# Half-height last contraction step and P·V split around the hidden-layer transposes, in a fused attention and FP4-MLP kernel

## The chip, the cores and the metric

The kernel runs on one core of a Trainium2 chip. The metric is the device time of one execution in microseconds. Before the change three executions took 551.61, 551.63 and 552.81 us, median 551.63 us. TensorE (PE in the profile) multiplies matrices, VectorE (DVE) and ScalarE (ACT) do element work and may read its output memory (PSUM), GpSimd (POOL) does element work in the on-chip memory, and SyncE (SP) issues DMAs.

## The reference

The input x is (2, 2048, 256), so 4096 rows of 256. All of it is f32:

```python
xn = _layernorm(x, axis=-1)
s = _L0_attn_ref(xn, Wq, Wk, Wv, Wo)
g = _silu(_L0_ffn_ref(xn, w_gate, w_up, w_down))
x = x + s * g
```

The attention has 16 heads of 16. Queries and keys are scaled to unit length, a distance penalty with a slope for each head is added, each query looks only at itself and the 127 keys ahead of it, then softmax, weights times values, and the output projection Wo. The MLP is `fp4_linear(silu(fp4_linear(x, w_gate)) * fp4_linear(x, w_up), w_down)` with a hidden width of 704. Each fp4_linear rounds both operands to the FP4 (E2M1) grid in blocks of 16 along the contraction, with a scale of its own for each block.

## The kernel before

The work is cut into 32 tiles of 128 rows. Each engine runs a program of its own, written out by hand, and semaphores tie them together. Each engine goes through its list strictly in order; there is no planner. The main loop has 36 turns (`for t in range(END)`, L477 for TensorE). The stages of a tile lie in different turns: in turn t TensorE does the Q/K/V projections of tile t+1, the scores of tile t-1, the weights-times-values product of tile t-3, gate and up of tile f = t-2, the down projection of tile g = t-3, and the output projection of tile t-4.

The order of TensorE in a turn is: `gate_mm(f)` (12 matmuls), `scores(t-1, 0)`, `pv(t-3)`, `tr_h(g)` (4 transposes), `tr_x(t+1)` (4 transposes), the first half of up (6), `scores(t-1, 1)`, the second half of up (6), `tr_tail(g)` (4 transposes), `scores(t-1, 2)`, `down_mm(g, 0, 4)` (12), `back(t-3)` (4 transposes), `wo_mm(t-4)` (6), `scores(t-1, 3)`, `down_mm(g, 4, FT)` (6), `qk_mm(t+1)` (6) and `v_mm(t+1)` (6). Products of f32 matrices are made of three matmuls over a high and a low part (`TERMS`, L270), so a contraction block of 128 costs three matmuls.

What the change touches:

- `down_mm` (L411) contracts the hidden width of 704 in FT = 6 blocks of 128. The last block holds only TAIL = 64 real rows. The other 64 rows of `hT` come from zero columns of `h_q` (`pad_h`), and those of the weights `wdn` are set to zero by `pad_wd` (L1060).
- `pad_wd` runs on GpSimd at the start, between the zeroing of the value tiles (`pad_vals`, L1057) and the writing of the key factors into them (`ones`, L1066). `ones` waits for `pad_wd` and for the DMA that brings `keyfac`.
- `pv` (L446) makes 64 matmuls for a tile, or 32 for the last tile of a batch row. There are four head groups with two parts each (own tile, next tile), and each part has four matmuls whose outputs lie in four different 32-partition strips of `bank_b`. Its waits stand ahead of the first one. The value step on VectorE (`values`, L658) must have read `bank_b` before.
- `tr_h` (L392) transposes the first four blocks of the quantized hidden layer into `bank_a`. It waits for `q_h` on GpSimd and for `silu` on ScalarE.
- `keep_pv` on ScalarE (L960) copies `bank_b` out when the whole of `pv` is done. It comes after `exp(t-1, 0)` and `hi_h`, and ahead of `hi_x`.

The matmuls of `scores` contract 48 rows, at partition 0 or 64, the heads in pairs. The matmuls of `pv` contract 128 rows and write 32 columns of weights. Nearly all others use 128 by 128.

Of the kernel before, what the change touches and what calls it, by code (L numbers as in the profile page):

```python
# [13 lines left out]
P = 128  # L14
BATCH, SEQ, D = 2, 2048, 256
HEADS, HD = 16, 16
# [3 lines left out]
TPB = SEQ // P  # L20
KT = D // P
FT = math.ceil(FF / P)
FP = FT * P
TAIL = FF - (FT - 1) * P
# [47 lines left out]
def build(nc, x_d, wproj_d, wg_d, wu_d, wd_d, keyfac_d, ident_d, out_d):  # L72
    ctx = ExitStack()
    with ctx:
        def sb(name, shape, dt=F32):
            return ctx.enter_context(nc.sbuf_tensor(name, shape, dt))

        def sem(name):
            return ctx.enter_context(nc.semaphore(name))
# [7 lines left out]
        wdn = [sb(f"wdn_{p}", [P, FT, D], F32R) for p in ("hi", "lo")]  # L87
# [5 lines left out]
        vals = sb("vals", [P, V_SLOTS, 2, HEADS, 32])  # L93
# [24 lines left out]
        hT = [sb(f"hT_{p}", [P, FT + KT, P], F32R) for p in ("hi", "lo")]  # L118
# [28 lines left out]
        bank_c = gt_all[:, 512:1024]  # L147
# [12 lines left out]
        stored = [sem(f"stored{i}") for i in range(Y_BUFS)]  # L160
        s_lot = [sem(f"lot{i}") for i in range(len(GU_LOTS) + len(WD_LOTS))]
        s_scales = [sem(f"scales{i}") for i in range(WD_SCALES + 1)]
        s_hi_wproj, s_lo_wproj, s_pad_stack, s_pad_h, s_pad_vals, s_pad_wd, s_ones = (
            sem(n) for n in ("hi_wproj", "lo_wproj", "pad_stack", "pad_h", "pad_vals", "pad_wd", "ones"))
        s_tr_wgu, s_hi_wgu, s_lo_wgu, s_tr_wd, s_hi_wd, s_lo_wd, s_hi_wo, s_lo_wo = (
            sem(n) for n in ("tr_wgu", "hi_wgu", "lo_wgu", "tr_wd", "hi_wd", "lo_wd", "hi_wo", "lo_wo"))
        s_qk_mm, s_v_mm, s_gate_mm, s_up_mm, s_wo_mm, s_down_mm, s_tr_x, s_tr_h, s_tr_tail, s_pv, s_back = (
            sem(n) for n in ("qk_mm", "v_mm", "gate_mm", "up_mm", "wo_mm", "down_mm", "tr_x", "tr_h", "tr_tail",
                             "s_pv", "s_back"))
        s_scores, s_exp, s_own, s_prev = (  # L170
            [sem(f"{n}{i}") for i in range(4)] for n in ("scores", "exp", "mask_own", "mask_prev"))
        s_stats, s_moments, s_var, s_neg_mean, s_xn, s_rs, s_ss, s_floor, s_unit = (
            sem(n) for n in ("s_stats", "s_moments", "s_var", "s_neg_mean", "s_xn", "s_rs", "s_ss", "s_floor", "s_unit"))
        s_qk_sq, s_hi_q, s_hi_k, s_lo_qk, s_vals = (
            sem(n) for n in ("s_qk_sq", "hi_q", "hi_k", "lo_qk", "s_vals"))
# [4 lines left out]
        s_fgate, s_pv_t, s_den, s_att, s_gated, s_y = (  # L180
            sem(n) for n in ("fgate", "s_pv_t", "s_den", "s_att", "gated", "s_y"))
# [37 lines left out]
        def halves(j):  # L219

            own, before = j % Q_SLOTS, (j - 1) % Q_SLOTS
            lo, hi = min(own, before), max(own, before)
            return (0 if own < before else 1), slice(lo, hi + 1, hi - lo)
# [4 lines left out]
        def final(j):  # L228
            return j % TPB == TPB - 1
# [9 lines left out]
        def exists(t):  # L239
            return 0 <= t < TILES  # L240
# [28 lines left out]
        def tensor_program(e):  # L269
# [10 lines left out]
            def transposes(b, srcs):  # L280
                for j, s in enumerate(srcs):
                    done = e.transpose(b[0:s.shape[1], j * P:(j + 1) * P], s, ident[:])  # L282
                return done
# [80 lines left out]
            def up_mm(f):  # L364
                if f >= 1:
                    e.wait_ge(s_hc, chain(f - 1, GRID))
                product(up_all[:, H0:512], xT[f % 2], KT, wgu, FF, FF + HALF)
# [24 lines left out]
            def tr_h(g):  # L392
                e.wait_ge(s_q_h, g + 1)
                if exists(g + 1):
                    e.wait_ge(s_silu, g + 2)
                else:
                    e.wait_ge(s_gated, g - 1)
                transposes(bank_a, [h_q[g % 2][:, k * P:(k + 1) * P] for k in range(4)]).then_inc(s_tr_h, 1)
# [12 lines left out]
            def down_mm(g, lo, hi):  # L411
                if lo == 0:
                    e.wait_ge(s_lo_h, g + 1)
                    if g == 0:
                        e.wait_ge(s_lo_wd, len(WD_GROUPS))
                        e.wait_ge(s_pad_wd, len(wdn))
                    if g + LAG + 2 < X_TURNS:
                        e.wait_ge(s_lo_x, g + LAG + 3)
                    elif exists(g + 1):
                        e.wait_ge(s_silu, g + 2)  # L420
                    else:
                        e.wait_ge(s_fgate, g)
                else:
                    e.wait_ge(s_lo_tail, g + 1)
                for k in range(lo, hi):
                    for n, (i, j) in enumerate(TERMS):
                        done = e.matmul(bank_c[:, 0:D], hT[i][:, k, :], wdn[j][:, k, :], start=k == 0 and n == 0,  # L427
                                        stop=k == FT - 1 and n == len(TERMS) - 1)
                if hi == FT:
                    done.then_inc(s_down_mm, 1)  # L430
# [12 lines left out]
                                    stop=n == len(terms) - 1)  # L443
                done.then_inc(s_wo_mm, 1)

            def pv(i):  # L446
                e.wait_ge(s_vals, i + 1)
                e.wait_ge(s_own[3], i + 1)
                if not final(i):
                    e.wait_ge(s_vals, i + 2)  # L450
                    e.wait_ge(s_prev[3], i + 1 - i // TPB)
                if exists(i + 3):
                    e.wait_ge(s_vals, i + 4)
                else:
                    e.wait_ge(s_att, i)
                own = halves(i)[0]
                nxt = 1 - halves(i + 1)[0]
                for grp in range(4):
                    for part in range(1 if final(i) else 2):
                        for n in range(GRP):  # L460
                            e_, b_ = divmod(n, 2)
                            t = i + part
                            pr = probs[t % P_BUFS][:, grp, b_ * 2 + e_, own if part == 0 else nxt, :]
                            va = vals[:, t % V_SLOTS, part, grp * GRP + n, :]
                            done = e.matmul(bank_b[32 * n:32 * n + 32, grp * P:(grp + 1) * P], va, pr,  # L465
                                            start=part == 0, stop=part == 1 or final(i))
                done.then_inc(s_pv, 1)

            def back(i):
                e.wait_ge(s_pv_t, i + 1)  # L470
# [6 lines left out]
            for t in range(END):  # L477
                f, g = t - LAG, t - LAG - 1
                if exists(f):
                    gate_mm(f)  # L480
                if exists(t - 1):
                    scores(t - 1, 0)
                if t == 1:
                    tr_wgu(0)
                    tr_wgu(1)
                if exists(t - 3):
                    pv(t - 3)
                if exists(g):
                    tr_h(g)
                if 0 <= t + 1 < X_TURNS:  # L490
                    tr_x(t + 1)
                if exists(f):
                    up_mm(f)
                if exists(t - 1):
                    scores(t - 1, 1)
                if t == 1:
                    tr_wgu(2)
                if exists(f):
                    up_mm_last(f)
                if exists(g) or exists(g - 1):  # L500
                    tr_tail(g)
                if exists(t - 1):
                    scores(t - 1, 2)
                if t == 1:
                    tr_wgu(3)
                if exists(g):
                    down_mm(g, 0, 4)
                if exists(t - 3):
                    back(t - 3)
                if exists(t - 4):  # L510
                    wo_mm(t - 4)
                if exists(t - 1):
                    scores(t - 1, 3)
                if exists(g):
                    down_mm(g, 4, FT)
                if t == 1:
                    tr_wgu(4)
                    tr_wgu(5)
                if exists(t + 1):
                    qk_mm(t + 1)  # L520
                if t == WD_TURN:
                    for n in range(len(WD_GROUPS)):
                        tr_wd(n)
                if exists(t + 1):
                    v_mm(t + 1)
# [507 lines left out]
        def gpsimd_program(e):  # L1033
# [23 lines left out]
            def pad_vals():  # L1057
                e.memset(vals[:, :, :, :, HD:32], 0.0).then_inc(s_pad_vals, 1)

            def pad_wd(i):  # L1060

                e.wait_ge(s_pad_vals, 1)
                e.tensor_copy(wdn[i][TAIL:P, FT - 1, :].rearrange("p (h d) -> p h d", d=32 - HD),
                              vals[TAIL:P, 0, 0, :, HD:32]).then_inc(s_pad_wd, 1)

            def ones(slot):  # L1066

                e.wait_ge(s_pad_wd, len(wdn))
                e.wait_ge(l_keyfac, 16)
                e.tensor_copy(vals[:, slot, :, :, HD], keyfac[:]).then_inc(s_ones, 1)  # L1070

# [99 lines left out]
            for i in range(S_BUFS):  # L1171
                pad_stack(i)
            pad_vals()
            for i in range(len(wdn)):
                pad_wd(i)
            for slot in range(V_SLOTS):
                ones(slot)
            ln_parts(0)
# [132 lines left out]
```

## Time and profile before

| what | value |
|---|---|
| profiled execution | 552.81 us |
| span, first to last instruction | 551.0 us |
| median of the three executions | 551.63 us |
| PE busy, share of the span | 487.9 us, 89% |
| VectorE / ScalarE / GpSimd busy | 434.0 / 401.3 / 431.1 us |
| mean granted TensorE clock | 0.947 of full |

The busy time of an engine is the union of its instructions. The ends of matmuls are modelled, so TensorE looks busy through short stops, and distances between starts tell more than durations. Line numbers are those of the kernel before. Tile names leave buffer numbers out: `gt` holds `bank_a` and `bank_c`, which are its two halves.

### The profile page before, as it was taken

Reading aid. Unit: us, or ns where it says so; the run is one execution under the profiler, and the core shown is the slowest. Engines: PE = TensorE matmul, PEld = TensorE weight load, DVE = VectorE, ACT = ScalarE, POOL = GpSimd, SP = SyncE. Lnnn points to the kernel's source line nnn. Section 1 sums busy time; section 2 is a strip of 40 time slices with the busy share of each in tenths; the row PEclk is TensorE's granted clock in tenths of the full one; section 3 lists DMA queues with packets and bytes.
Section 4 is the critical chain, followed back from the end, with each engine's and each line's share of the span. In section 5 each row is a group of like instructions: output and inputs, shape, how many; then the busy total and the mean of one; then the engine's idle time right before and its main releaser. Section 6 shows DMA issues by size and latency. Waiting matters only on the chain. (4 is left out here: it accounts for less than half of the span.)

```text
span 551.0 us, 13894 instructions
## 1 busy us (share of the span) xinstructions
PE 487.9 (89%) x4962; PEld 413.6 (75%) x4962; DVE 434.0 (79%) x848; ACT 401.3 (73%) x572; POOL 431.1 (78%) x941
## 2 busy tenths in 40 slices
PE   0335659999999999999999999999999999998975
PEld 0223538888888888888888888888888888887765
DVE  5887756888888888888888888888888888887552
ACT  3136546888888888888887888888888888888721
POOL 7786963788888888888887888888888888877521
PEclk9756858999999999999999999999999999999997
DMA  8111020122232223222131113222222122221000
GB/s 308 45 39 28 12 76 1 40 49 50 50 87 49 50 50 87 49 49 49 44 83 34 32 45 87 49 51 49 49 49 51 49 50 49 49 49 43 8 21 19
DMA packets 78037, 29.36 MB, mean 53 GB/s; under 512 B 67472, under 2 KB 77456, under 8 KB 77968
## 3 DMA queue, kind: packets, MB, share of 16 engines
q1 hardware_dynamic: 77680, 28.38, 19.7%
q8 instruction: 40, 0.66, 0.5%
q14 instruction: 29, 0.24, 0.2%
q10 hardware_dynamic: 288, 0.08, 0.1%
HBM read 7.49 MB, written 4.19 MB: 21 GB/s over the span
## 5 line engine op out<-in xcount | busy, mean ns | idle before, releaser
L944 ACT ACTIVATE probs<-scores 128x1024 f32<-128x1024 f32 (+1 forms) x128 | 128.3, 1003 | 25.8 <-PE scores L389 21.2
L1075 POOL TENSOR_SCALAR_AFFINE_SELECT probs<-probs 128x512 f32<-128x512 f32 x128 | 82.2, 643 | 23.1 <-ACT probs L944 20.0
L1082 POOL TENSOR_SCALAR_AFFINE_SELECT probs<-probs 128x512 f32<-128x512 f32 x120 | 76.4, 636 | 0.0
L465 PE MATMUL bank_b<-probs,vals 128*32 128x128 f32 x1984 | 60.8, 274 | 3.0 <-DVE att L679 1.0
L427 PE MATMUL gt<-wdn_hi,hT_hi 128*128 128x256 f32 x192 | 61.1, 318 | 0.6 <-DVE xT_lo L582 0.6
L465 PEld LDWEIGHTS bank_b<-probs,vals 128*32 128x32 f32 x1984 | 53.0, 110 | 10.7 <-DVE vals L666 8.9
L1108 POOL TENSOR_TENSOR h_q<-h_grid,h_scale 128x704 f32<-128x704 bf16 x32 | 44.3, 1385 | 21.1 <-DVE h_grid L617 21.1
L952 ACT ACTIVATE gate<-gt 128x704 f32<-128x704 f32 x32 | 24.2, 757 | 43.2 <-PE gt L276 43.2
L427 PE MATMUL gt<-wdn_lo,hT_hi 128*128 128x256 f32 x192 | 54.8, 285 | 0.0
L427 PE MATMUL gt<-wdn_hi,hT_lo 128*128 128x256 f32 x192 | 54.6, 284 | 0.0
L389 PE MATMUL scores<-qk_slots 48*128 48x256 f16 x480 | 47.3, 276 | 3.0 <-ACT probs L944 3.0
L276 PE MATMUL gt<-wgu_hi,xT_hi 128*128 128x352 f32 x128 | 43.4, 339 | 4.8 <-DVE wgu_lo L702 2.1
L276 PE MATMUL up<-wgu_hi,xT_hi 128*128 128x352 f32 x128 | 47.5, 371 | 0.0
L276 PE MATMUL bank_q<-wproj_hi,xT_hi 128*128 128x512 f32 x64 | 27.8, 434 | 21.8 <-DVE qk_stack L654 18.6
L427 PEld LDWEIGHTS gt<-wdn_hi,hT_hi 128*128 128x128 f32 x192 | 36.6, 191 | 13.2 <-issue 13.0
L276 PE MATMUL gt<-wgu_lo,xT_hi 128*128 128x352 f32 x128 | 42.7, 334 | 0.0
L276 PE MATMUL gt<-wgu_hi,xT_lo 128*128 128x352 f32 x128 | 42.5, 332 | 0.0
L276 PE MATMUL up<-wgu_lo,xT_hi 128*128 128x352 f32 x128 | 41.5, 324 | 0.0
L565 DVE TENSOR_TENSOR xq<-xn,x_rscale 128x256 f32<-128x256 f32 x32 | 15.1, 472 | 33.1 <-PE gt L282 33.0
L276 PE MATMUL up<-wgu_hi,xT_lo 128*128 128x352 f32 x128 | 41.2, 322 | 0.0
L944 ACT ACT_TABLE_LOAD x31 | 39.8, 1283 | 0.5
L958 ACT ACT_TABLE_LOAD x30 | 38.5, 1283 | 0.5
(146 smaller groups left out, 1584.1 us busy)
## 6 DMA issues: line engine op xcount, KB each, us to landing
x_all<-x SPq DMA_DIRECT2D x8, 512.0 KB, 4.0
out<-y SPq DMA_DIRECT2D x32, 128.0 KB, 1.7
x_all<-wproj SPq DMA_DIRECT2D x1, 768.0 KB, 6.8
dn_raw<-wd SPq DMA_DIRECT2D x1, 704.0 KB, 8.5
probs<-wg SPq DMA_DIRECT2D x1, 640.0 KB, 5.2
probs<-wu SPq DMA_DIRECT2D x1, 640.0 KB, 7.2
qk_slots<-qk_stack SPq DMA_TRANSPOSE x32, 3.7
x_all<-wproj SPq DMA_DIRECT2D x1, 256.0 KB, 8.7
```

What stands on the lines that cost most here:

```text
L276: done = e.matmul(out, lhs[i][:, k0 + kt, :], rhs[j][:, kt, lo:hi], start=n == 0, stop=n == len(terms) - 1)
L389: done = e.matmul(sc[:, b_, e_], keys, qk_slots[r, pair, head // 2, :], start=True, stop=True)
L427: done = e.matmul(bank_c[:, 0:D], hT[i][:, k, :], wdn[j][:, k, :], start=k == 0 and n == 0, stop=k == FT - 1 and n == len(TERMS) - 1)
L465: done = e.matmul(bank_b[32 * n:32 * n + 32, grp * P:(grp + 1) * P], va, pr, start=part == 0, stop=part == 1 or final(i))
L565: e.tensor_tensor(blocks(xq[t % 2][:]), blocks(xn[t % XN_BUFS][:]), per_block(x_rscale[:]), ALU.mult).then_inc(s_xc, 1)
L944: e.activation(probs[j % P_BUFS][:, grp, :, side(j), :], sc[:, :, :, side(j), :].rearrange("p b e h q -> p (b e) h q"), ACT.Exp).then_inc( ...
L952: e.activation(gate[:], gt, ACT.Silu).then_inc(s_silu, 1)
L958: e.activation(ffn_gate[g % FG_BUFS][:], bank_c[:, 0:D], ACT.Silu).then_inc(s_fgate, 1)
L1075: e.affine_select(out=own, in_=own, compare_op=ALU.is_ge, fill=0.0, base=0, pattern=[[0, GRP], [-1, P]], channel_multiplier=1).then_inc(s_ ...
L1082: e.affine_select(out=part, in_=part, compare_op=ALU.is_gt, fill=0.0, base=0, pattern=[[0, GRP], [1, P]], channel_multiplier=-1).then_inc( ...
L1108: e.tensor_tensor(blocks(h_q[t % 2][:, 0:FF]), blocks(h_grid[:]), per_block(h_scale[:]), ALU.mult).then_inc(s_q_h, 1)
```

## The change

Three edits. The last contraction block of `down_mm` is cut to the first 64 partitions of both operands. `pad_wd`, its semaphore and both waits on it go, and `ones` waits for `pad_vals` alone. `pv` takes a list of head groups: groups 0 and 1, with all the waits, stay where `pv` was, `tr_h(g)` follows, and groups 2 and 3, with the signal, come after it.

```diff
@@ down_mm
                     if g == 0:
                         e.wait_ge(s_lo_wd, len(WD_GROUPS))
-                        e.wait_ge(s_pad_wd, len(wdn))
...
                 for k in range(lo, hi):
+                    r = slice(0, TAIL if k == FT - 1 else P)
                     for n, (i, j) in enumerate(TERMS):
-                        done = e.matmul(bank_c[:, 0:D], hT[i][:, k, :], wdn[j][:, k, :], start=k == 0 and n == 0,
+                        done = e.matmul(bank_c[:, 0:D], hT[i][r, k, :], wdn[j][r, k, :], start=k == 0 and n == 0,
                                         stop=k == FT - 1 and n == len(TERMS) - 1)
@@ pv
-            def pv(i):
-                e.wait_ge(s_vals, i + 1)
-                e.wait_ge(s_own[3], i + 1)
...
+            def pv(i, grps):
+                if 0 in grps:
+                    e.wait_ge(s_vals, i + 1)
+                    e.wait_ge(s_own[3], i + 1)
...
-                for grp in range(4):
+                for grp in grps:
...
-                done.then_inc(s_pv, 1)
+                if 3 in grps:
+                    done.then_inc(s_pv, 1)
@@ turn of TensorE
                 if exists(t - 3):
-                    pv(t - 3)
+                    pv(t - 3, (0, 1))
                 if exists(g):
                     tr_h(g)
+                if exists(t - 3):
+                    pv(t - 3, (2, 3))
@@ gpsimd_program
-            def pad_wd(i):
+            def ones(slot):
 
                 e.wait_ge(s_pad_vals, 1)
-                e.tensor_copy(wdn[i][TAIL:P, FT - 1, :].rearrange("p (h d) -> p h d", d=32 - HD),
-                              vals[TAIL:P, 0, 0, :, HD:32]).then_inc(s_pad_wd, 1)
-
-            def ones(slot):
-
-                e.wait_ge(s_pad_wd, len(wdn))
                 e.wait_ge(l_keyfac, 16)
...
             pad_vals()
-            for i in range(len(wdn)):
-                pad_wd(i)
```

## Rows read from the trace of the kernel before

**Rows 1.** Busy time by stretch, steady turns; (x): instructions; PEclk: share of full clock.

```profile
101.00:523.00 422.00, 416.57 (x4454) 355.54 (x4451) 351.26 (x701) 347.98 (x487) 354.22 (x782) 1.00 0.20 50
```

**Rows 2.** Chain that ended last: start us, us, what.

```profile
467.22 1.95 PE bank_b L465 x64
...
481.88 1.95 PE bank_b L465 x64
```

**Rows 3.** Timeline of PE, one turn: start, us, engine, line, op, tiles, shapes, count.

```profile
466.76 0.39 PE L389 MATMUL scores<-qk_slots 48*128 48x256 f16 x4
467.22 1.95 PE L465 MATMUL bank_b<-probs,vals 128*32 128x128 f32 x64
469.11 0.66 PE L282 MATMUL gt<-ident,h_q 128*128 128x128 f32 x4
469.60 0.38 PE L282 MATMUL gt<-ident,xn 128*128 128x128 f32 x2
469.82 0.38 PE L282 MATMUL gt<-ident,xq 128*128 128x128 f32 x2
...
472.71 0.38 PE L282 MATMUL bank_b<-ident,att 128*128 128x128 f32 x2
473.03 0.39 PE L389 MATMUL scores<-qk_slots 48*128 48x256 f16 x4
473.35 0.39 PE L427 MATMUL gt<-wdn_hi,hT_hi 128*128 128x256 f32 x1
473.57 0.29 PE L427 MATMUL gt<-wdn_lo,hT_hi 128*128 128x256 f32 x1
473.69 0.28 PE L427 MATMUL gt<-wdn_hi,hT_lo 128*128 128x256 f32 x1
```

**Rows 4.** Timeline of PE, the turn whose P·V product has 32 matmuls.

```profile
305.82 0.39 PE L389 MATMUL scores<-qk_slots 48*128 48x256 f16 x4
306.14 1.08 PE L465 MATMUL bank_b<-probs,vals 128*32 128x128 f32 x32
307.15 0.66 PE L282 MATMUL gt<-ident,h_q 128*128 128x128 f32 x4
```

**Rows 5.** Timeline of PE, turn 33, which has no scores.

```profile
523.84 0.32 PE L276 MATMUL gt<-wgu_lo,xT_hi 128*128 128x352 f32 x1
524.00 0.32 PE L276 MATMUL gt<-wgu_hi,xT_lo 128*128 128x352 f32 x1
524.25 1.95 PE L465 MATMUL bank_b<-probs,vals 128*32 128x128 f32 x64
```

**Rows 6.** Waits, 101 to 523 us: engine, line, releaser: us in total, times, longest.

```profile
PEld bank_b L465 <- DVE vals L666: 8.5, 27, 0.4
```

**Rows 7.** Timeline of VectorE in the turn of rows 3.

```profile
466.39 0.68 DVE L666 TENSOR_TENSOR vals<-bank_b,keyfac 128x512 f32<-128x512 f32 x1
...
472.49 0.68 DVE L582 TENSOR_TENSOR xT_lo<-gt,xT_hi 128x512 fp32r<-128x512 f32 x1
```

**Rows 8.** Timeline of ScalarE in the turn of rows 3.

```profile
468.94 1.03 ACT L944 ACTIVATE probs<-scores 128x1024 f32<-128x1024 f32 x1
469.86 0.59 ACT L848 ACTIVATE hT_hi<-gt 128x512 fp32r<-128x512 f32 x1
470.33 0.60 ACT L848 ACTIVATE pv_t<-bank_b 128x512 f32<-128x512 f32 x1
```

**Rows 9.** Timeline of GpSimd at the start.

```profile
5.10 0.68 POOL L1070 COPY vals<-keyfac 128x32 f32<-128x32 f32 x4 [0.78 <-DMA keyfac<-key_factors]
```

**Rows 10.** Timeline of PE, the first gate matmul of the second half, turns 32 and 33.

```profile
509.08 0.43 PE L276 MATMUL gt<-wgu_hi,xT_hi 128*128 128x352 f32 x1 [0.37 <-ACT ffn_gate L958]
523.09 0.43 PE L276 MATMUL gt<-wgu_hi,xT_hi 128*128 128x352 f32 x1 [0.79 <-ACT ffn_gate L958]
```

**Rows 11.** Timeline of PE in the prologue, transposes of the down weights.

```profile
78.75 0.69 PE L282 MATMUL bank_b<-ident,dn_raw 128*128 128x128 f32 x2 [1.41 <-DVE wdn_lo L715]
79.23 0.64 PE L282 MATMUL bank_b<-ident,dn_raw 128*64 128x128 f32 x2
```

More of the change, by code:

```diff
@@ L162, in build @@
         s_scales = [sem(f"scales{i}") for i in range(WD_SCALES + 1)]
-        s_hi_wproj, s_lo_wproj, s_pad_stack, s_pad_h, s_pad_vals, s_pad_wd, s_ones = (
-            sem(n) for n in ("hi_wproj", "lo_wproj", "pad_stack", "pad_h", "pad_vals", "pad_wd", "ones"))
+        s_hi_wproj, s_lo_wproj, s_pad_stack, s_pad_h, s_pad_vals, s_ones = (
+            sem(n) for n in ("hi_wproj", "lo_wproj", "pad_stack", "pad_h", "pad_vals", "ones"))
         s_tr_wgu, s_hi_wgu, s_lo_wgu, s_tr_wd, s_hi_wd, s_lo_wd, s_hi_wo, s_lo_wo = (
@@ L444, in wo_mm @@
                 done.then_inc(s_wo_mm, 1)
-            def pv(i):
-                e.wait_ge(s_vals, i + 1)
-                e.wait_ge(s_own[3], i + 1)
[L449 to L455, printed above, removed]
+            def pv(i, grps):
+                if 0 in grps:
+                    e.wait_ge(s_vals, i + 1)
+                    e.wait_ge(s_own[3], i + 1)
+                    if not final(i):
+                        e.wait_ge(s_vals, i + 2)
+                        e.wait_ge(s_prev[3], i + 1 - i // TPB)
+                    if exists(i + 3):
+                        e.wait_ge(s_vals, i + 4)
+                    else:
+                        e.wait_ge(s_att, i)
                 own = halves(i)[0]
                 nxt = 1 - halves(i + 1)[0]
-                for grp in range(4):
+                for grp in grps:
                     for part in range(1 if final(i) else 2):
```

## The prediction

> **What bounds the kernel now.** I read the busy time by stretch first. From 101 to 523 us TensorE is busy for 416.57 of 422.00 us at the full clock, while VectorE, ScalarE and GpSimd are busy for 348 to 354 [rows 1]. The chain of waits says the same: it stays on TensorE from turn to turn, and one P·V product starts 14.66 us after the last (467.22 and 481.88) [rows 2]. So I read TensorE's timeline by distances between starts. Matmul ends are modelled, and the starts show what a step really costs.
>
> Inside a run of one shape the steps are regular: down matmuls follow each other by 0.12 us (473.57 to 473.69), and f32 transposes by 0.11 us (two from 469.60 to 469.82) [rows 3]. Wherever the shape of the weights changes there is a gap on top:
>
> - 128*128 to 48*128: two transposes at 472.71 should take 0.22 us, the scores start after 0.32. Extra 0.10 [rows 3].
> - 48*128 to 128*128: four score matmuls, two pairs at 0.12, should take 0.24 and the down matmul starts after 0.32. Extra 0.08. Its second matmul then comes 0.22 after the first where 0.12 is the pace. Extra 0.10. Together 0.18 [rows 3].
> - 128*32 to 128*128: a P·V of 64 takes 1.89 us until the transposes start, one of 32 takes 1.01, so 32 matmuls cost 0.88 and 0.13 is left [rows 3, 4]. The four transposes then last 0.49 (469.11 to 469.60) instead of 0.44. Extra 0.05. Together 0.18.
> - 128*128 to 128*32: gate matmuls step by 0.16, the P·V starts 0.25 after the last. Extra 0.09 [rows 5].
>
> There is one real wait in a steady turn. Scores to P·V takes 0.46 us (466.76 to 467.22), where the turn of 32 takes 0.32 (305.82 to 306.14) [rows 3, 4]. The wait is for the value step on VectorE, which ends at 467.07 [rows 7], and it occurs 27 times [rows 6]. The excess is 0.46 - 0.32 = 0.14, which I round down to 0.13 for the two decimals. TensorE's own order of work sets the remaining 14.5 us.
>
> **The change part by part.**
>
> *P·V split.* Before, TensorE goes scores, P·V, eight transposes. After, it goes scores, half P·V, four transposes, half P·V, four transposes. No matmul is added, only two changes of shape. In starts: before 1.89 + 0.49 = 2.38 us up to the transposes of x. After: 1.01 for the first half, 0.49 for the four transposes, 0.09 for turning from 128*128 to 128*32, 1.01 for the second half, and 0.05 by which the next transposes are stretched. That is 2.65, so 0.27; with the 0.10 that transposes to scores show in place of 0.09, 0.28 [rows 3 to 5]. I take 0.29, since the fractions below 0.01 add up over four terms. All of it lies on TensorE, on the path. It happens in the 32 turns 3 to 34: 32 x 0.29 = 9.3 us. The last one is mostly the same: there the transposes wait for the hidden layer, and the second half of P·V now lies behind that wait, with the later copy of P·V behind it. I price it as the others. The bounds: 0 if the turns of shape hide, 0.45 if both cost what the dearest pair shows twice over.
>
> What the split could give back is an earlier `tr_h`. It starts about 0.9 us earlier, but the ScalarE copy behind it starts at 469.86, in the tail of the exponential that runs from 468.94 to 469.97 [rows 8]. It is that exponential which holds it, so nothing comes of it. What is late next is the P·V copy at 470.33 [rows 8]: the second half would start 1.01 + 0.49 + 0.09 after 467.22 and end 0.88 plus 0.27 of pipeline (a matmul of 0.38 less the 0.11 step [rows 3]) later, at 469.96. That still is ahead of 470.33, by 0.4 us. Its cover holds.
>
> *The 64-row block.* Three matmuls at the same place, with the same 256 columns, contract 64 rows instead of 128. Does the time fall with the rows? The score matmuls have 256 columns and only 48 rows, and their pairs step like a 128-row down matmul [rows 3]. So nothing is gained in the product. What is new is a change of shape on both sides: the first of the three comes after a 128*128 matmul, and `qk_mm` behind them is 128*128 again. The trace has no 64-row matmul. The nearest rows are those of 48 rows. Going in costs 0.10, plus 0.10 for the second matmul, which I add because these are the same kind of operand as the down matmul that shows it at 473.57. Going out costs 0.08 + 0.10. That is 0.38; I take 0.37. The lower bound is 0, from the only other rows of a half-size shape: two transposes of 128*128 at 78.75 are followed by two of 128*64 at 79.23, 0.48 later, and their ends (79.44 and 79.87) lie two steps of 0.21 apart, so that turn shows no gap [rows 11]. The upper bound is 0.75, if each of the three matmuls pays the 0.10 and the turns cost twice. I side with the 48-row rows, because they are rows of row-limited products and the others are transposes with fewer columns.
>
> The Trainium skill, "TensorEngine Tiling (Array Packing)", section "Tiling Modes", says that changing the tiling mode, not just the tile, drains TensorE. By that rule the 64-row block pays at both edges, as the sum has it. The 128*64 row does not agree with the rule, the 48*128 and 128*32 rows do.
>
> How many turns pay? The block stands in turns 3 to 34. Behind those of turns 31 and 32 there is no `qk_mm`, and the gate matmuls then wait 0.37 and 0.79 us for ScalarE [rows 10]. Those two are hidden. In turn 33 the next P·V waits for VectorE anyway, so I leave it out as well. That leaves 29: 29 x 0.37 = 10.7 us.
>
> *What is given back.* The value step is reached through ScalarE's exponential of the last score group, and the 64-row block lies between that group and P·V on TensorE's side. With 0.37 us more there, the wait of 0.13 vanishes, in 27 turns [rows 6]: minus 3.5 us. Next in line would be the low part of x, which VectorE ends at 473.17 for the down matmul at 473.35 [rows 7, 3], 0.18 ahead. TensorE gets later against it, so it doesn't bind.
>
> *Padding at the start.* The two copies go from GpSimd, but `ones` then stood 0.78 us idle for the DMA of `keyfac` [rows 9]. They are hidden now; their going gives 0. The waits removed on TensorE were met long before. If the DMA came earlier, up to 0.8 us would be seen.
>
> Sum: 9.3 + 10.7 - 3.5 = 16.5 us. The span goes from 551.0 to 567.5, and the profiled execution of 552.8 to 569.3. The median of the runs shown lies 1.2 us below that execution, so the time is 551.6 + 16.5 = 568.1; I say **568 us**, 3% slower.
>
> **The rivals.**
>
> *The 64-row block is free.* TensorE treats 64 rows like 128, as it did with the 128*64 transposes. For it: rows 11. Against it: every turn to and from 48 rows pays. Then the wait for the values stays too: 551.6 + 9.3 = 561 us.
>
> *The 64-row block is dear.* The loads of its weights don't overlap the matmul ahead, and each of the three pays. Against it: the second score pair follows the first by the plain 0.12. With 0.6 for it: 551.6 + 9.3 + 29 x 0.6 - 3.5 = 575 us.
>
> *TensorE is not the bound, the loop over the other engines is.* From the last score group over the exponential, the squares, the roots on GpSimd and the low part of x back to the down matmul there are only 0.18 us of slack in 14.66 [rows 3, 7]. If that loop ran the show, added TensorE time would vanish in waits and the time would stay at 552 us. Against it: apart from P·V each step of TensorE follows the one ahead at its own pace, so after 0.18 us a turn TensorE is alone.
>
> *Faster.* The earlier transposes of the hidden layer let ScalarE copy early, this pulls the low parts, the down matmuls and with them the exponential of the last score group ahead, so that the values are there when P·V asks. It would give the 27 waits of 0.13, 3.5 us: 548 us. It decides only if ScalarE's copy at 469.86 is held by the transposes and not by the exponential ahead of it, and only if the changes of shape cost under 0.13 us a turn. Both speak against it [rows 3, 8].
>
> **How the numbers follow.** What a measurement can tell from no change is about 0.3%. Main forecast 0.63, 564 to 572 by the size of its terms; free 64-row block 0.21; dear block 0.07; other loop 0.05; faster 0.04. The range of 560 to 572 holds the first two, and leaves out under 0.2. Faster by over 0.3% 0.04, within 0.05, slower 0.91.
>
> **What would show it.** In the changed profile the down group should have a 64*128 form three times a turn. Its first start should lie 0.2 us behind the matmul ahead, its second 0.2 behind that, and the first `bank_q` start 0.2 behind its last. If those are 0.12, the free-block rival is right. P·V should appear as 32 + 32 with about 1.01 us from start to the next shape, and scores to P·V should be 0.32. The turn should be 14.66 + 0.29 + 0.37 - 0.13 = 15.19 us. A turn of 14.7, with new waits of TensorE for VectorE or ScalarE, would make the reading of the bound wrong.

## The result and the profile after

The changed kernel takes 569.05 us (median of four executions, 567.19 to 569.78) where the one before takes 552.03 us (551.61 to 552.81). The ratio is 1.030, with a 95% interval of 1.027 to 1.033: slower by 17 us, or 3%. The profiled execution took 569.26 us, and its span is 567.5 us against 551.0.

Of the page of the changed kernel, busy time by engine (us, share of the span, instructions) and the granted TensorE clock in 40 slices. TensorE is busy for 18 us more, and the mean clock is as it was (0.946 against 0.947); the median moved by 17:

```profile
PE 506.1 (89%) x4962; PEld 413.0 (73%) x4962; DVE 438.6 (77%) x848; ACT 402.0 (71%) x572; POOL 430.5 (76%) x939
...
PEclk9756959999999999999999999999999999999996
```

The chain of waits of the changed kernel (start us, us, what) stays on TensorE through the whole steady turn. From one first half of P·V to the next it is now 15.19 us, where rows 2 have 14.66:

```profile
480.23 1.01 PE bank_b L466 x32
...
495.42 1.01 PE bank_b L466 x32
```

The timeline of TensorE in that turn corresponds to rows 3:

```profile
479.84 0.39 PE L389 MATMUL scores<-qk_slots 48*128 48x256 f16 x4
480.16 1.08 PE L466 MATMUL bank_b<-probs,vals 128*32 128x128 f32 x32
481.17 0.66 PE L282 MATMUL gt<-ident,h_q 128*128 128x128 f32 x4
481.76 1.08 PE L466 MATMUL bank_b<-probs,vals 128*32 128x128 f32 x32
482.77 0.44 PE L282 MATMUL gt<-ident,xn 128*128 128x128 f32 x2
483.05 0.38 PE L282 MATMUL gt<-ident,xq 128*128 128x128 f32 x2
483.18 0.41 PE L276 MATMUL up<-wgu_hi,xT_hi 128*128 128x352 f32 x1
...
489.35 0.39 PE L389 MATMUL scores<-qk_slots 48*128 48x256 f16 x4
489.67 0.39 PE L427 MATMUL gt<-wdn_hi,hT_hi 128*128 128x256 f32 x1
...
490.01 0.28 PE L427 MATMUL gt<-wdn_hi,hT_lo 128*128 128x256 f32 x1
490.23 0.38 PE L427 MATMUL gt<-wdn_hi,hT_hi 64*128 64x256 f32 x1
490.45 0.28 PE L427 MATMUL gt<-wdn_lo,hT_hi 64*128 64x256 f32 x1
490.57 0.27 PE L427 MATMUL gt<-wdn_hi,hT_lo 64*128 64x256 f32 x1
490.77 0.50 PE L276 MATMUL bank_q<-wproj_hi,xT_hi 128*128 128x512 f32 x1
491.11 0.40 PE L276 MATMUL bank_q<-wproj_lo,xT_hi 128*128 128x512 f32 x1
491.34 0.39 PE L276 MATMUL bank_q<-wproj_hi,xT_lo 128*128 128x512 f32 x1
```

Three things can be read off by starts:

- *The 64-row block.* In the trace it is the form 64*128, three matmuls. It starts 0.22 us after the matmul ahead (pace 0.12), its second matmul 0.22 after its first, `bank_q` 0.20 after its last, and the second `bank_q` 0.34 after the first (pace 0.23). The extras are 0.10, 0.10, 0.08 and 0.11: 0.39 us.
- *The split.* From the start of P·V to the first up matmul it is 3.02 us (480.16 to 483.18). Before it was 2.74: P·V starts at 467.22 in rows 3, and the up matmul in the line below. That is 0.28 us.
- *The wait.* Scores to P·V is 0.32 us instead of the 0.46 of rows 3. The 0.14 are gone.

```profile
469.96 0.41 PE L276 MATMUL up<-wgu_hi,xT_hi 128*128 128x352 f32 x1
```

Together 0.39 + 0.28 - 0.14 = 0.53 us, and 14.66 + 0.53 = 15.19.

The earlier transposes of the hidden layer gave nothing back, as forecast. ScalarE's copy of them starts at 482.93, right behind the exponential that runs from 482.01 for 1.02 us, and the copy of P·V at 483.41, after P·V's second half.

### The profile page after: what moved, and what is told of

Its sections match the earlier page's. It is cut to its first block and busy times, and to the rows that moved or that the text cites. A ratio compares the mean times of both kernels' runs of the same rounds, so it can differ in the third digit from the quotient of the medians.

```text
span 567.5 us, 13891 instructions
## 1 busy us (share of the span) xinstructions
PE 506.1 (89%) x4962; PEld 413.0 (73%) x4962; DVE 438.6 (77%) x848; ACT 402.0 (71%) x572; POOL 430.5 (76%) x939
## 5 line engine op out<-in xcount | busy, mean ns | idle before, releaser
L466 PE MATMUL bank_b<-probs,vals 128*32 128x128 f32 x1984 | 67.9, 277 | 0.8 <-DVE att L683 0.8
L427 PE MATMUL gt<-wdn_hi,hT_hi 128*128 128x256 f32 x192 | 64.4, 335 | 0.2 <-DVE xT_lo L586 0.2
L466 PEld LDWEIGHTS bank_b<-probs,vals 128*32 128x32 f32 x1984 | 50.5, 110 | 13.1 <-issue 12.9
L276 PE MATMUL bank_q<-wproj_hi,xT_hi 128*128 128x512 f32 x64 | 30.6, 478 | 22.5 <-DVE qk_stack L658 19.3
L427 PEld LDWEIGHTS gt<-wdn_hi,hT_hi 128*128 128x128 f32 x192 | 36.5, 190 | 17.1 <-issue 12.4
```

The costliest lines, as they stand in the source:

```text
L276: done = e.matmul(out, lhs[i][:, k0 + kt, :], rhs[j][:, kt, lo:hi], start=n == 0, stop=n == len(terms) - 1)
L427: done = e.matmul(bank_c[:, 0:D], hT[i][r, k, :], wdn[j][r, k, :], start=k == 0 and n == 0, stop=k == FT - 1 and n == len(TERMS) - 1)
```

## Experiments

### Each edit alone

The first run has the 64-row block and the removed padding, the second only the split.

```diff
# e1_block_only, against the changed kernel
-                    pv(t - 3, (0, 1))
+                    pv(t - 3, (0, 1, 2, 3))
                 if exists(g):
                     tr_h(g)
-                if exists(t - 3):
-                    pv(t - 3, (2, 3))
```

> The 64-row block and the removed padding alone; P.V stays whole. Main theory (each change of weight shape costs TensorE a fixed time, and the block's cost covers the steady wait for the values): the block costs 0.39 us a turn as in the changed profile, the wait of 0.14 us goes, turn 14.66 + 0.25 = 14.91 us, 29 turns: about +7.5 us, 559.5 us. Rival 'the two edits hurt each other' (the cost comes from both together, by a loop over the other engines): about half of the 17 us would not be seen here and there would be new waits of TensorE; under 555 us. Rival 'the wait stays': 552 + 29 x 0.39 = 563 us.

Measured: 558.89 us against 551.81, ratio 1.0123 (1.0106 to 1.0139). The turn is 14.91 us, and scores to P·V is 0.32 (472.03 to 472.35):

```profile
472.03 0.39 PE L389 MATMUL scores<-qk_slots 48*128 48x256 f16 x4
472.35 0.52 PE L466 MATMUL bank_b<-probs,vals 128*32 128x128 f32 x10
```

```diff
# e2_split_only, against the kernel before (pv as in the changed kernel)
-                    pv(t - 3)
+                    pv(t - 3, (0, 1))
                 if exists(g):
                     tr_h(g)
+                if exists(t - 3):
+                    pv(t - 3, (2, 3))
```

> The split of P.V alone; block of 128 rows, padding kept. Main theory: +0.28 us a turn for two more changes of shape, and the wait of 0.14 us ahead of P.V stays, since nothing between the last score group and P.V got longer: turn 14.94 us, 32 turns, about +9 us, 561 us, and scores to P.V 0.46 us. Rival 'the split also shifts VectorE, so that the wait goes': turn 14.80 us, 556.5 us.

Measured: 561.84 us, ratio 1.0177 (1.0158 to 1.0197). The turn is 14.95 us, and the wait ahead of P·V is still there, 0.46 from 475.02 to 475.48:

```profile
475.02 0.39 PE L389 MATMUL scores<-qk_slots 48*128 48x256 f16 x4
475.48 1.08 PE L466 MATMUL bank_b<-probs,vals 128*32 128x128 f32 x32
```

The two losses are 7.1 and 10.0 us. Their sum, 17.1, agrees with the 17.0 us of the whole change, and by the turn 0.25 + 0.29 with 0.53. So no interaction of the edits shows; the intervals would hide one of about 1 us. The block hides the wait. The split leaves it as it was; it lies behind P·V in the turn, not ahead of it.

### Is it the matmul or its neighbours?

```diff
# e3_block_at_scores, against e1_block_only: block order 5, 4 instead of 4, 5
-                for k in range(lo, hi):
+                for k in range(lo, hi) if hi < FT else reversed(range(lo, hi)):
...
-                                        stop=k == FT - 1 and n == len(TERMS) - 1)
+                                        stop=hi == FT and k == lo and n == len(TERMS) - 1)
```

> As e1_block_only, but the 64-row block is issued first in its group of six, straight behind the scores, which use 64 rows of the array at most as well; the full block follows. Theory 'the edges cost, not the matmuls' in the form 'what counts is the size of the tile of the array': scores to block is no change, only block to full is, and that one was paid before as scores to full: 14.66 us a turn, 552 us. Theory 'any change of row count costs' (48 to 64 to 128): one more edge of 0.18 us, less the wait of 0.14: +0.04 a turn, 553 to 554 us, with a gap of 0.1 at both edges in the timeline. Theory 'a 64-row matmul is dear by itself': as e1, 559 us.

Measured: 552.6 us, ratio 1.0013 (1.0000 to 1.0026), turn 14.66 us. TensorE's timeline:

```profile
489.68 0.39 PE L389 MATMUL scores<-qk_slots 48*128 48x256 f16 x4
489.83 0.36 PE L427 MATMUL gt<-wdn_hi,hT_hi 64*128 64x256 f32 x1
490.03 0.28 PE L427 MATMUL gt<-wdn_lo,hT_hi 64*128 64x256 f32 x1
490.15 0.28 PE L427 MATMUL gt<-wdn_hi,hT_lo 64*128 64x256 f32 x1
490.36 0.38 PE L427 MATMUL gt<-wdn_hi,hT_hi 128*128 128x256 f32 x1
490.58 0.28 PE L427 MATMUL gt<-wdn_lo,hT_hi 128*128 128x256 f32 x1
490.69 0.29 PE L427 MATMUL gt<-wdn_hi,hT_lo 128*128 128x256 f32 x1
490.82 0.39 PE L276 MATMUL bank_q<-wproj_hi,xT_hi 128*128 128x512 f32 x1
```

Scores to `bank_q` is 1.14 us (489.68 to 490.82). In the kernel before it is 1.14 too, and in the changed one 1.42 (489.35 to 490.77):

```profile
476.13 0.39 PE L389 MATMUL scores<-qk_slots 48*128 48x256 f16 x4
...
477.27 0.40 PE L276 MATMUL bank_q<-wproj_hi,xT_hi 128*128 128x512 f32 x1
```

The same three matmuls cost nothing extra once they stand beside the scores. The first starts early, within the scores' last pair, and the second follows 0.20 us later. From the start of the last pair (0.12 after 489.68) to that second one it is 0.23 us, two plain steps of 0.12, although one shape has 48 rows and the other 64. So the matmuls themselves cost the same as 128-row ones. What is paid is the change between 64 and 128 rows, and not that between 48 and 64. That both of these use the same size of tile of the array is the reading that fits; no run tells it from others.

```diff
# e4_block_three_visits, against e1_block_only: the last six alternate, full, 64 rows, full, ...
+                steps = [(k, n) for k in range(lo, hi) for n in range(len(TERMS))]
+                if hi == FT:
+                    steps = [(k, n) for n in range(len(TERMS)) for k in (FT - 2, FT - 1)]
+                for k, n in steps:
...
```

> As e1_block_only, but the six matmuls of the last two blocks alternate: full, 64-row, full, 64-row, full, 64-row. Same matmuls, six edges instead of two. Theory 'edges cost 0.18 to 0.20 each': 3 x 0.39 less the wait 0.14 = +1.03 us a turn, 29 turns, about +30 us, 582 us. If only the drain (0.09 and 0.08) is paid and the stretch of the second matmul is not, since there is no second of the same shape: 3 x 0.18 - 0.14 = +0.4 us a turn, 564 us. Theory 'the matmuls cost, not the edges': as e1, 559 us.

Measured: 581.27 us, ratio 1.0524 (1.0505 to 1.0544), turn 15.68 us. In the timeline each of the `gt` lines merges one full and one 64-row matmul, and shows the form of the first:

```profile
485.42 0.70 PE L430 MATMUL gt<-wdn_hi,hT_hi 128*128 128x256 f32 x2
486.05 0.70 PE L430 MATMUL gt<-wdn_lo,hT_hi 128*128 128x256 f32 x2
486.67 0.70 PE L430 MATMUL gt<-wdn_hi,hT_lo 128*128 128x256 f32 x2
487.30 0.50 PE L276 MATMUL bank_q<-wproj_hi,xT_hi 128*128 128x512 f32 x1
487.64 0.39 PE L276 MATMUL bank_q<-wproj_lo,xT_hi 128*128 128x512 f32 x1
```

A pair takes 0.63 us where two matmuls of one shape take 0.24. So each visit costs 0.39 us, the same as the single one of the change, and three of them 1.17, less the wait of 0.14 that they cover: 1.03 us a turn. Each change of shape costs the same 0.19 or 0.20 us here, two or six of them in a turn, even when no second matmul of the shape follows.

### The shape that showed no gap

```diff
# e8_transpose_64_columns, against e3_block_at_scores, in tr_tail
-[h_q[g % 2][:, k * P:(k + 1) * P] for k in range(4, FT)])
+[h_q[g % 2][:, k * P:min(k * P + P, FF)] for k in range(4, FT)])
```

> As e3_block_at_scores, and the second transpose of the hidden layer's tail in every turn loads only 64 columns of weights (128*64) between two transposes of 128*128; rows 64 to 127 of its output keep what was there, and the 64-row block does not read them. This is the shape of rows 11 in the steady turn. Theory 'every change of the tile's size costs': two more edges, full to 64 columns and back, 0.1 + 0.15 to 0.18 us a turn, 32 turns, less the wait of 0.14 where it covers: plus 8 us, 560 us, since the transposes lie behind the wait and not ahead of it. Theory 'transposes are loaded alike whatever their columns' (rows 11): no gap, steps of 0.11, as e3_block_at_scores, 552 to 553 us.

Measured: 553.12 us, ratio 1.0012 (1.0000 to 1.0023), turn 14.66 us. The groups by shape (count | busy us, mean ns | idle) have the 64-column transposes beside their neighbours, at the same duration, and the timeline shows plain steps of 0.11 (two in 0.22) through the place:

```profile
L282 PE MATMUL bank_b<-ident,h_q 128*64 128x128 f32 x29 | 7.9, 271 | 0.0
L282 PE MATMUL bank_b<-ident,h_q 128*128 128x128 f32 x29 | 7.8, 270 | 0.0
```

```profile
487.66 0.38 PE L282 MATMUL bank_b<-ident,h_q 128*128 128x128 f32 x2
487.88 0.38 PE L282 MATMUL bank_b<-ident,att 128*128 128x128 f32 x2
```

So rows 11 were read rightly, although by modelled ends. A transpose with half the columns shows no cost of a change of shape. It was only no guide for a product with half the rows.

### Who sets the turn, before and after?

```diff
# e9a_before_one_less and e9b_after_one_less: one matmul less in the last block (the output lacks its term)
                     for n, (i, j) in enumerate(TERMS):
+                        if k == FT - 1 and n == 1:
+                            continue
```

> The kernel before without one matmul of 0.12 us a turn: the product with the low part of the weights in the last block of down_mm (its term is left out of the output). It asks who sets the turn of 14.66 us. Theory 'a loop of VectorE and GpSimd does' (from the step that scales q and k by their roots over VectorE's whole list to h_grid, over GpSimd's h_q, the two statistics steps, the roots, back to that step), with TensorE 0.14 us below it: the wait ahead of P.V grows to 0.26 us and the time stays, 552 us. Theory 'TensorE does, and waits only for the values': minus 31 x 0.12 = 3.7 us, 548 us.

> The changed kernel without the same matmul. TensorE has no wait in its turn of 15.19 us, so the full matmul comes off: 15.07 us a turn, minus 29 to 31 x 0.12 = 3.5 us or more, 565 us. If a loop of the other engines set this one too: 569 us.

Measured: 553.32 us on the kernel before, ratio 1.0017 (1.0006 to 1.0029), and 564.93 us on the changed one, ratio to before 1.0227 (1.0209 to 1.0245) against the 1.030 of the whole change. The changed kernel's turn falls from 15.19 to 15.07 us, so there TensorE sets the steady turn. In the kernel before the turn stays 14.65 us and scores to P·V grows to 0.58 (466.81 to 467.39):

```profile
466.81 0.39 PE L389 MATMUL scores<-qk_slots 48*128 48x256 f16 x4
467.39 0.43 PE L467 MATMUL bank_b<-probs,vals 128*32 128x128 f32 x8 [0.19 <-DVE vals L668]
```

The first of the two told less than I wanted. The matmul that I took out lies between the last scores and P·V, and there a path over ScalarE runs beside TensorE. The run says that this stretch of TensorE was covered. It doesn't say by which path.

### The paths beside TensorE

Two orders were changed, each on both kernels. On VectorE the value step moves ahead of the sum of squares:

```diff
# e5_values_first and e6_after_values_first, VectorE
-                if exists(t):
+                if exists(t) and t <= WD_TURN + 1:
                     values(t)
...
+                if exists(t + 1) and t > WD_TURN:
+                    values(t + 1)
                 if exists(t + 1):
                     squares(t + 1)
```

> The kernel before, with one change of order on VectorE: from turn 3 on the value step of tile t+1 runs ahead of the sum of squares of tile t+1 instead of behind it. Theory 'the wait ahead of P.V is VectorE's order': the value step needs only v_mm, which is over by 465.1 in the turn of rows 3, and VectorE stood idle then; the wait of 0.14 us goes, turn 14.52 us, 27 turns: minus 3.8 us, 548 us. Rival 'the chain behind the squares is what counts': squares end 0.2 us later, the roots on GpSimd, the low part of x and the down matmuls (0.18 us of slack) follow, and the gain is lost there: 551 to 553 us, with waits of TensorE for the low part of x.

> The same change of VectorE's order on the changed kernel. Main theory: there the wait ahead of P.V is already covered by the 64-row block's cost, so nothing is left to gain: as the changed kernel, 568 to 569 us, turn 15.19 us. Rival 'the wait is still paid somewhere': 565 us.

Measured: 554.18 us, ratio 1.0042 (1.0026 to 1.0057), on the kernel before, and 568.3 us on the changed one, ratio 1.0292 (1.0274 to 1.0309). There the turn stays 15.19 us, and the time is within the scatter of the changed kernel. On the kernel before I expected 548. The wait ahead of P·V went as expected. It came back ahead of the down matmuls, and the turn grew to 14.78 us. The waits between 101 and 526 us (engine, line, releaser: us in all, times, longest):

```profile
DVE bank_q L645 <- POOL rsq L1162: 20.9, 26, 1.0
...
PE gt L427 <- DVE xT_lo L582: 5.8, 23, 0.8
```

VectorE now waits 0.8 us a turn for the roots of GpSimd, its low part of x comes later, and TensorE waits for that. In the kernel before the first of these waits was 13.3 us over 28 turns, and the second 0.6 us in two.

On GpSimd the two statistics steps of the layernorm move ahead of `h_q`:

```diff
# e10_stats_early and e11_after_stats_early, GpSimd
-                if exists(t + 2):
+                if exists(t + 2) and t < 4:
                     ln_parts(t + 2)
...
+                if exists(t + 3) and t >= 3:
+                    ln_parts(t + 3)
                 if exists(f):
                     q_h(f)
```

> The kernel before, with one change of order on GpSimd: the two statistics steps of the layernorm (ss and neg_mean from moments, 0.6 us together) run ahead of h_q, where GpSimd stood 0.58 us idle, and not behind it, from turn 3 on. Theory 'loop of VectorE and GpSimd': the loop gets 0.6 us shorter, TensorE at 14.52 us takes over, the wait ahead of P.V goes: 27 x 0.14, minus 3.8 us, 548 us. Theory 'the values wait for ScalarE's chain from the last score group': no change, 552 us.

> The same order of GpSimd on the changed kernel. TensorE sets the turn there, at 15.19 us, with no wait: nothing to gain, 568 to 569 us, on every theory but that in which the loop of the other engines still sets it (565 us).

Measured: 552.47 us, ratio 0.9995 (0.9984 to 1.0007), and 568.63 us on the changed kernel, ratio 1.0296 (1.0278 to 1.0314), with the turn of 15.19 us. The GpSimd path did get shorter; its waits in the kernel with the statistics early, 101 to 523 us:

```profile
PEld bank_b L465 <- DVE vals L666: 8.7, 27, 0.4
...
DVE bank_q L645 <- POOL rsq L1160: 4.6, 23, 0.2
```

VectorE's wait for the roots falls from 13.3 to 4.6 us, but TensorE's for the values stays as in rows 6, and so does the turn of 14.66 us. My theory that the GpSimd loop alone held the kernel fell with this. The reading that fits both runs is that there are two paths, and each edit took one of them away. The next run tests it.

```diff
# e12_both_orders, against the kernel before: both edits (the removed lines left out here)
...
+                if exists(t + 1) and t > WD_TURN:
+                    values(t + 1)
...
+                if exists(t + 3) and t >= 3:
+                    ln_parts(t + 3)
```

> The kernel before with both changes of order: the value step ahead of the squares on VectorE (e5) and the two statistics steps ahead of h_q on GpSimd (e10). Theory 'two paths around TensorE of nearly the same length': one goes from the last score group over ScalarE and VectorE's squares to the value step, the other over VectorE's list, GpSimd's h_q and roots to the low part of x. e5 took the first away and left the second in place, e10 the second and left the first. With both gone TensorE's own 14.52 us a turn sets the pace: minus 27 x 0.14 = 3.8 us, 548 us, no wait of TensorE ahead of P.V or of the down matmuls. Rival 'the reordered squares make the second path as long again': as e5, 553 to 554 us. Rival 'TensorE's wait is held by something else in both': 552 us.

Measured: 548.86 us against 552.00, ratio 0.9939 (0.9922 to 0.9957). It beats both kernels, by 0.6% the one before. The turn is 14.52 us, and in the chain P·V follows the scores without the gap of 0.07 us that the kernel before has there (467.16 to 467.22):

```profile
447.35 1.88 PE bank_b L465 x64
...
461.87 1.89 PE bank_b L465 x64
```

## Why the prediction was right, and where it was not

*The block.* Predicted 0.37 us a turn from the 48-row rows, measured 0.39. It lies well inside the bounds of 0 and 0.75. e3 and e4 show that the cause is the change of shape at the two edges, as argued: no extra cost beside the scores, three times the cost with three visits. The one thing that pulled the other way, the 64-column transposes of rows 11, holds again in e8 and does not carry over to products.

The Trainium skill, "TensorEngine Tiling (Array Packing)", section "Tiling Modes", says that changing the tiling mode, not just the tile, drains TensorE. By that rule e3 comes out free if 48 and 64 rows use the same size of tile, and so it did, with scores to `bank_q` at 1.14 us. The transposes of e8 show no stop; whether their shape changes the mode at all, no run here shows.

*The split.* Predicted 0.29, measured 0.28 a turn, and 10.0 us alone against the 9.3 predicted, which lies within the interval of e2 (8.7 to 10.9). One term was mis-sized: I priced the last turn like the others. There the second half of P·V stands behind the wait for the hidden layer, and from that wait's end to the next transposes of `bank_b` it takes 2.85 us (552.05 to 554.90 in the trace of after) where it took 2.29 (537.15 to 539.44 in that of before). That is 0.56 us, not 0.29. The granted clock was 0.50 there in both traces, which the prediction left out.

*The wait.* Predicted to go with 0.13 us in 27 turns, it measured 0.14 and went. The reasoning behind it, that the block covers it because it lies between the last scores and P·V, fits e1 and e2: with the block alone the wait is gone, with the split alone scores to P·V stays at 0.46 us.

*What bounds the kernel before.* Here a step failed. I wrote that TensorE's own order sets all but the wait, and that the path over the low part of x is 0.18 us ahead and does not bind. That 0.18 us was the slack at TensorE alone. The path also closes on itself without TensorE, from VectorE's `h_grid` over GpSimd's `h_q` and its roots to VectorE's `bank_q` and on to the next `h_grid`. In the kernel before:

```profile
457.20 0.70 DVE L645 TENSOR_TENSOR bank_q<-bank_q,rsq 128x512 f32<-128x512 f32 x1 [0.52 <-POOL rsq L1160]
464.54 0.89 DVE L617 SCALAR_TENSOR_TENSOR h_grid<-h_square,up 128x704 bf16<-128x704 bf16 x1
465.50 1.39 POOL L1108 TENSOR_TENSOR h_q<-h_grid,h_scale 128x704 f32<-128x704 bf16 x1 [0.58 <-DVE h_grid L617]
471.88 0.70 DVE L645 TENSOR_TENSOR bank_q<-bank_q,rsq 128x512 f32<-128x512 f32 x1 [0.52 <-POOL rsq L1160]
```

The two engines wait for each other in this loop, and the timelines of both show no other wait inside it. So it takes 14.68 us in this turn by itself, all of the turn. In e5 it is longer still: the turn grew to 14.78 us, and TensorE waited for the low part of x. e10 shortened it, and the turn stayed at 14.66, which leaves the path over the values. Only e12, with both out of the way, shows TensorE's own 14.52. For the change this had no effect in the steady turns, because a turn of 15.19 us leaves both paths behind. It would have ruined a forecast of a small gain, as it ruined my expectation of e5. The rival of the loop over the other engines was thus half true of the kernel before, and wrong for the steady turns of the changed one, where e6 and e11 find nothing to gain and e9b finds all of what it takes from TensorE.

*Padding.* Predicted 0. In the changed kernel the key factors are written at 5.08 us, where rows 9 have 5.10; GpSimd waits 1.57 us for that DMA instead of 0.78. The copies were hidden, as read.

*The whole.* Predicted span 567.5 us, measured 567.5. The predicted median was 568, the measured one 569.05; 1 us is about the scatter from execution to execution (567.19 to 569.78). That the spans agree to the last digit is luck, as a comparison by stretches shows:

| stretch, us | before | after | more | predicted |
|---|---|---|---|---|
| start to first P·V | 86.81 | 86.69 | -0.1 | 0 |
| first to last P·V | 446.91 | 461.94 | 15.0 | 15.8 |
| last P·V to end | 17.33 | 18.91 | 1.6 | 0.7 |

In the middle stretch the prediction took every turn from 3 to 30 for a steady one. Around the end of the first batch row three turns grew by only 0.42, 0.18 and 0.18 us instead of 0.53 (after, the P·V starts are 283.61, 298.69, 313.57 and 328.23; before, 276.78, 291.44, 306.14 and 320.62). There the chain of the changed kernel runs over GpSimd's roots and the low part of x (start us, us, what), so part of what TensorE had to do more was covered:

```profile
317.75 0.27 POOL rsq L1158
...
318.64 0.69 DVE xT_lo L586
```

At the end the granted clock was down for about 10 us (550.7 to 561.0) in the trace of after and for about 7 (537.0 to 543.8) in that of before. The prediction has no term for the clock. How much of the 1.6 us it makes isn't shown: in e11, the changed kernel with another order on GpSimd, it was down for 7 us, and the last stretch took 17.64.

## What to carry over

On an engine that is the bound, count changes of the weights' shape as instructions of their own: each cost 0.19 us here, more than one and a half down matmuls of 0.12 us. Put matmuls beside others between whose shapes no change is paid (the 64-row block beside the 48-row scores was free), and don't cut a step's rows or interleave two shapes for the sake of saved work that takes no less time. And when a wait is short and comes every turn, ask for every path that is as long as the turn, also for a loop of two engines that wait only for each other: removing one of two gave nothing or a loss, removing both gave 3 us.

## What the runs showed of the hardware

- A matmul of 64 rows and 256 columns keeps the pace of one of 128 rows, 0.12 us.
- Going from 128*128 to 64*128 weights or back costs 0.18 to 0.20 us, in two parts of about half: the first matmul starts late, and the second follows it late. I had not been sure that the second part is paid when the matmul that follows already has another shape. It is: e4 has 0.39 us for each visit of a single matmul.
- From 48*128 to 64*128 weights there is no such cost (e3), and none for 128*64 weights between 128*128 ones in f32 transposes (e8, steps of 0.11 us).
- With the values ahead of the squares, the turn was 0.12 us longer than before (14.78 against 14.66). From `h_q` to its last root step GpSimd took 6.20 us (468.56 to 474.76) instead of 6.09 (465.50 to 471.59), with the same steps: one root step took 0.47 us instead of 0.26, another step 0.30 instead of 0.57. Whether they slow down beside certain steps of VectorE was not tested, and it stays open.
